# Routed feature parts: the 64-row half of a chosen tile is turned once and copied to both partition halves by ScalarE

## What was changed

TensorE no longer makes the third product of a chosen tile: the last 64 features stand in PSUM once, in partitions 0 to 63. ScalarE, which copied a half's two tiles with one instruction, uses three where chosen tiles are among them: one for the pieces of 128 features (and the fixed tile, if there is one), and two that read the same 64 partitions of PSUM and write them to the lower and the upper 64 partitions of SBUF.

```diff
                 for c in range(PIECES[bank]):
-                    lo, width, times = columns(bank, g, 2 * h + j)[c]
+                    lo, width, _ = columns(bank, g, 2 * h + j)[c]
                     lo += W_IN[bank] * (2 * h + j)
                     at = 128 * (PIECES[bank] * j + c)
                     last = nc.tensor.transpose(psT[n % 4][0:width, at:at + 128], xb[G % ROWBUFS][:, lo:lo + width], ident[:])
-                    if times == 2:
-                        last = nc.tensor.matmul(psT[n % 4][width:2 * width, at:at + 128], xb[G % ROWBUFS][:, lo:lo + width],
-                                                ident[:], start=True, stop=True)
...
+            def by_tile(a):
+                return a.rearrange("p (j c m) -> p j c m", j=2, c=2)
...
-                last = nc.scalar.activation(xT[n % 4][:, 0:2 * each], psT[n % 4][:, 0:2 * each], ACT.Copy)
+                src, dst = psT[n % 4], xT[n % 4]
+                doubled = [j for j in range(2) if columns(bank, g, 2 * h + j)[-1][2] == 2]
+                if not doubled:
+                    last = nc.scalar.activation(dst[:, 0:2 * each], src[:, 0:2 * each], ACT.Copy)
+                elif len(doubled) == 1:
+                    nc.scalar.activation(dst[:, 0:384], src[:, 0:384], ACT.Copy)
+                    for upper in range(2):
+                        last = nc.scalar.activation(dst[64 * upper:64 * upper + 64, 384:512], src[0:64, 384:512], ACT.Copy)
+                else:
+                    nc.scalar.activation(by_tile(dst[:])[:, :, 0, :], by_tile(src[:])[:, :, 0, :], ACT.Copy)
+                    for upper in range(2):
+                        last = nc.scalar.activation(by_tile(dst[64 * upper:64 * upper + 64])[:, :, 1, :],
+                                                    by_tile(src[0:64])[:, :, 1, :], ACT.Copy)
                 last.then_inc(t_sb, 1)
```

## The program it belongs to

```python
logits_fk = jnp.einsum('bsd,nd->bsn', x @ W_fk + b_fk, emb_fk_n)
w_fk, _ = topk_sparsify(jax.nn.softmax(logits_fk, axis=-1), K)        # K = 4
all_h = jnp.einsum('bsd,ndr->bsnr', x, f_know)     # f_know: 128 x 192 x 128
h = jnp.einsum('bsnr,bsn->bsr', all_h, w_fk)
all_out = jnp.einsum('bsr,nrd->bsnd', h, r_know)   # r_know: 128 x 128 x 192
out = jnp.einsum('bsnd,bsn->bsd', all_out, w_rk)
```

## Baseline

| | before |
|---|---|
| time, median of 3 runs | 1205.1 us (1200.69 to 1206.36) |
| the profiled execution: time, span | 1204.12 us, 1202.4 us |
| TensorE matmul busy | 809.1 us, 67% of the span |
| ScalarE busy | 288.4 us, 24% |
| VectorE busy | 582.9 us, 48% |
| mean granted TensorE clock | 0.809 of full speed |
| DMA over the span | 241.63 MB, 201 GB/s |

### Its profile

How to read it: one execution, slowest core, us unless ns; L and a number is a source line. 1 busy time by engine, 2 the same in 40 slices (tenths; PEclk the granted TensorE clock), 3 DMA queues, 4 the chain that set the end, 5 groups by cost and what they waited for, 6 DMA issues and landing times. The chain is left out here.

```text
span 1202.4 us, 22840 instructions
## 1 busy us (share of the span) xinstructions
PE 809.1 (67%) x8857; PEld 480.8 (40%) x8857; DVE 582.9 (48%) x1522; ACT 288.4 (24%) x510; POOL 236.7 (20%) x238
## 2 busy tenths in 40 slices
PE   6991996431899996742499868765662178966663
PEld 2451762221677765521245434332331056333232
DVE  7643338987699974888211112232225423322222
ACT  1121334210477771201212211111111123100000
POOL 5001000000111100176000445375704400000000
PEclk8995998785799997765689979876765577988886
DMA  9014020003930000852488899998992289999994
GB/s 308 21 24 102 1 28 26 0 0 85 423 142 2 2 2 17 288 233 69 156 290 262 267 384 392 333 337 262 337 283 81 78 238 381 412 425 428 427 393 96
DMA packets 137898, 241.63 MB, mean 201 GB/s; under 512 B 34688, under 2 KB 108576, under 8 KB 132160
## 3 DMA queue, kind: packets, MB, share of 16 engines
q1 hardware_dynamic: 92160, 191.77, 44.3%
q10 hardware_dynamic: 37696, 32.43, 8.2%
q0 software_dynamic: 7936, 16.00, 4.3%
HBM read 185.75 MB, written 54.39 MB: 200 GB/s over the span
## 5 line engine op out<-in xcount | busy, mean ns | idle before, releaser
L1871 DVE COPY rd_yb<-psO 128x256 f32<-128x256 f32 (+1 forms) x112 | 55.0, 491 | 253.9 <-PE psO L1749 107.9
L1819 ACT ACTIVATE rd_xT<-psT 128x512 f32<-128x512 f32 (+1 forms) x112 | 53.2, 489 | 274.7 <-issue 106.9
L1708 PE MATMUL psT<-keep_ident,keep_h_all 128*128 128x128 f32 x336 | 76.5, 333 | 42.1 <-DMA keep_h_all<-x_slots 30.2
L1651 POOL DMA_INDIRECT rd_got<-f_slots,keep_pos x48 | 47.0, 980 | 137.0 <-DMA f_slots<-rd_yb 122.9
L1708 PEld LDWEIGHTS psT<-keep_ident,keep_h_all 128*128 128x128 f32 x336 | 37.7, 154 | 78.9 <-DMA keep_h_all<-x_slots 31.1
L1123 POOL DMA_INDIRECT x_slots<-keep_oT_all,keep_pos x48 | 47.7, 994 | 84.2 <-DVE keep_pos L1458 69.9
L1651 POOL DMA_INDIRECT rd_got<-r_slots,keep_pos x48 | 49.5, 1031 | 65.5 <-DVE keep_oT_all L1907 40.6
L2096 PE MATMUL pss<-w_s,hT_s 128*32 128x192 f32 x768 | 40.3, 366 | 24.2 <-DMA w_s<-in_slot_w 24.2
L914 PE MATMUL psY<-S,mix 128*96 128x288 f32 x192 | 54.7, 438 | 0.4 <-DVE GX L1039 0.4
L1123 POOL DMA_INDIRECT g_slots<-keep_xT_all,keep_pos x48 | 47.0, 978 | 34.9 <-DVE keep_xT_all L1882 20.9
L2209 DVE COPY hrow_s<-pss 128x384 f32<-128x384 f32 x32 | 16.4, 553 | 76.5 <-PE pss L2076 76.5
(11 more groups left out here) (358 smaller groups left out, 1696.2 us busy)
## 6 DMA issues: line engine op xcount, KB each, us to landing
w_s<-in_slot_w SPq DMA_DIRECT2D x32, 2304.0 KB, 29.2
rd_wd<-in_f_know SPq DMA_DIRECT2D x124, 96.0 KB
rd_wd<-in_r_know SPq DMA_DIRECT2D x124, 96.0 KB
x_slots<-zeros SPq DMA_DIRECT2D x12, 896.0 KB, 11.9
keep_h_all<-x_slots SPq DMA_DIRECT2D x28, 384.0 KB
r_slots<-rd_yb ACTq DMA_DIRECT2D x28, 384.0 KB
g_slots<-zeros SPq DMA_DIRECT2D x8, 896.0 KB, 21.4
f_slots<-rd_yb ACTq DMA_DIRECT2D x28, 256.0 KB
```

The source lines that it names most:

```text
L1651: nc.gpsimd.indirect_dma_start(got[bank][:, i - HT * half, k, :], None, SLOTS_OUT[bank][half], bass.IndirectOffsetOnAxis(pos[:, 2 * i + ba ...
L1708: last = nc.tensor.transpose(psT[n % 4][0:width, at:at + 128], xb[G % ROWBUFS][:, lo:lo + width], ident[:])
L1819: last = nc.scalar.activation(xT[n % 4][:, 0:2 * each], psT[n % 4][:, 0:2 * each], ACT.Copy)
L1871: op.tensor_copy(yb[G % ROWBUFS][:, cols * h:cols * h + cols], psO[n % 4][:, 0:cols]).then_inc(y_sb, 1)
```

## Forecast, written ahead of the run

The prediction took TensorE to bound the feature parts up to about 690 us and DMA transfers after. The 10 us of 28 products, less 2 to 3 us for transfers, left a 7.5 us gain: 1197.5 us, range 1190 to 1205.5.

## Measured

The kernel needs nearly the same time, 0.4% less.

The changed kernel took 1197.38 us (median of 20 runs, 1191.05 to 1204.73), the kernel before, measured beside it, 1201.92 us (20 runs, 1195.79 to 1216.59). The ratio is 0.996 with a 95% interval of 0.9943 to 0.9976: a gain of 4.8 us, between 2.9 and 6.9 us, or 0.24 to 0.57%. It is smaller than the TensorE time that was taken out, 48 products of 0.36 us or 17.3 us.

What follows compares the result with a forecast made beforehand.

Steps and rivals of the forecast that it cites:

- The price of a product: In both feature parts, each of the 48 removed products holds TensorE for 0.36 us, from its start to the next.
- What limits the parts: Feature parts: TensorE nearly without pause up to about 690 us, DMA 0.85 to 0.87 busy; then DMA share 1.02 to 766.
- The 2 to 3 us taken off the 10 us for the transfers: Part 0: 28 products before 690 us give 10 us, less 2 to 3 for fitting the same transfers into less time.
- The 20 products behind 690 us, counted as none or 1 us: Where DMA is saturated, their 7 us of TensorE time mostly lengthen a wait for a load; none or 1 us counted.
- What ends the feature parts earlier should pass to the end: After the feature parts: gathers, restore parts and all that follows wait for them, so the 7.5 us left should carry through.
- ScalarE, "I expect no wait": Feature parts: two more copies per half cost ScalarE an estimated 0.6 us; 1.5 us of slack covers it, no wait.
- The way to the other side: Feature parts: transfers set the pace, TensorE's pauses lower its clock, about 1209 us; slower by over 0.5% had chance 0.08.

Runs made afterwards that it cites:

- light transfers: A quarter of each chosen feature matrix and, in part 1, of the fixed restore matrices loaded: 1195.56 us on the kernel before, 1190.00 us on the changed kernel.
- few issues: On top of light transfers, 3 of a full group's 8 chosen loads issued from part 0's eighth group to part 1's end: kernel before 1191.62 us, changed kernel 1175.87 us.

## Afterwards

### Why the forecast landed in its range, and which of its terms failed

**The outcome.** The change took 48 products out of TensorE's stream and gained 4.8 us (2.9 to 6.9) of 1201.92. The forecast was 1197.5 us and the time 1197.38, but that they meet so closely is luck. The forecast started from 1205.1 us, the median of three runs and 3.2 us too high, and the gain of 7.6 us that it stood for was 2.8 us too large, just above the interval; the two errors cancel. The largest chance, 0.55, stood on a gain of over 0.5%; the measured 0.4% lies below, though its interval reaches 0.57%.

**The main cause.** About 17 us of TensorE work went, and about a quarter of it came through. What held the rest back is the number of loads of chosen matrices, which SyncE and ScalarE issue one at a time, and not their bytes alone. The runs that show it come in pairs, the same edit without and with the change. With a quarter of the bytes of the chosen matrices the change gained 4.3 us, with the fixed restore matrices cut as well 5.6 us, but with five of a full group's eight chosen loads not issued on top of that it gained 15.8 us. By the scatter of their runs these gaps are good to an estimated 3 us each, so the last is clear of the others. How the number of loads acts is read from the traces: with light transfers and the change SyncE took 5.23 us for a group's loads where TensorE took 4.44 us for its products, and with few issues SyncE kept up. When TensorE is done sooner, it runs into waits for the loads of these streams or for a copy behind them, and its clock falls to the half level.

**The price of a product: right.** The forecast took 0.36 us from one start to the next. A full-clock group has two of them. Before, a group takes 5.16 us, from one copy of VectorE to the same copy a group later:

```profile
633.29 0.42 DVE L1871 COPY rd_yb<-psO 128x256 f32<-128x256 f32 x1 [3.32 <-PE psO L1749]
...
638.45 0.42 DVE L1871 COPY rd_yb<-psO 128x256 f32<-128x256 f32 x1 [3.32 <-PE psO L1749]
```

After, 4.44 us:

```profile
618.59 0.42 DVE L1883 COPY rd_yb<-psO 128x256 f32<-128x256 f32 x1 [2.68 <-PE psO L1746]
...
623.03 0.42 DVE L1883 COPY rd_yb<-psO 128x256 f32<-128x256 f32 x1 [2.59 <-PE psO L1746]
```

The difference, 0.72 us, is two times 0.36.

**What limits the parts: only half right.** From a TensorE almost without a pause and DMA engines 0.87 busy the forecast took part 0 to be bound by TensorE, with the transfers' bytes as the next limit. It left out SyncE. In the kernel before SyncE issues a group's loads like this (line 1667 loads token rows):

```profile
628.56 4.43 SPq L1622 DMA_DIRECT2D rd_wd<-in_f_know  x5
633.04 0.42 SPq L1667 DMA_DIRECT2D keep_h_all<-x_slots  x1
634.00 5.28 SPq L1622 DMA_DIRECT2D rd_wd<-in_f_know  x5
639.33 0.44 SPq L1667 DMA_DIRECT2D keep_h_all<-x_slots  x1
```

That is 5.4 us from 628.56 to 634.00, without a wait for TensorE, for a group that TensorE needed 5.16 us for. Over the whole part SyncE still waited 9.9 us for TensorE, so it did not set the pace yet; but the next limit lay right beside the old one. The Trainium skill, "Perfetto Trace Analysis", What "DMA-bound" means, lists a sequencer that is solid with DMA issues beside the DMA engines themselves. The rows of this case agree in part: with light transfers and the change SyncE waited for TensorE only 6.2 us of part 0's 70.1, but of some 0.8 us a load the issue itself is 0.33 us, and reading the matrix's number into a register is 0.27 us.

**The 2 to 3 us taken off the 10 us for the transfers: mis-sized, and with the wrong reason.** The loss was about 5 us of the 10, twice the size. It isn't bytes: with the bytes of the chosen loads cut to a quarter, part 0 at a DMA share of 0.64, the gain stayed at 4.3 us.

**The 20 products behind 690 us, counted as none or 1 us: borne out at full size.** The change left part 1 no shorter (94.7 and 96.6 us in the traces). The reason given, saturated DMA engines, does not suffice: with chosen and fixed matrices cut to a quarter and the share at 0.78, part 1 was still only 1.9 us shorter.

**"What ends the feature parts earlier should pass to the end": not seen at full size.** No trace at full size shows the feature parts shorter. Both together took 175.3 us in the kernel before and 170.8 with the third product put back into the changed kernel; without the product they took 176.2 us in the changed kernel, 175.3 with ScalarE's one old copy, and 174.9 with part 0's copies on VectorE. One trace differs from another by as much as the gain, so where in the kernel the 4.8 us come out is not shown. The restore parts, in which the change leaves every instruction as it was, took 145.5 and 143.9 us with the product and 140.1, 141.2 and 143.0 without.

**ScalarE, "I expect no wait": wrong, but not by the copies it counted.** The two further copies cost nothing: alone, with the third product kept, they left the time at 0.9995 (0.9962 to 1.0028) of the kernel before, and leaving them out beside the removed product gave 0.9956, no better than the whole change. Yet TensorE waited 2.6 us for copies in part 0, since a copy can stand behind three load issues, 4.38 us in one case; with the product gone and the one old copy it still waited 1.6 us. Moving part 0's copies to VectorE took these waits away and gained nothing (0.9971, 0.9939 to 1.0003): TensorE then waited 8.3 us for loads.

**The way to the other side was half seen.** The forecast named pauses that lower the clock, with a time of 1209 us. The clock did fall: mean 0.91 to 0.84 in part 0 and 0.89 to 0.75 in part 1, which is why TensorE's busy time in the two parts fell by 5.2 us only. The other traces at full size agree for part 1: 0.86 with the product put back, 0.78 and 0.75 in the two further ones without it. The lower clock did not turn the gain into a loss; that it largely fills time in which TensorE would wait anyway is our reading, which no run tests.

**What stays open.** Loads were left out only on top of the light transfers, not at full size, and a load that isn't issued also leaves the queues and can't be waited for; so it is shown that the number of loads matters and that their bytes alone don't, but not how much of it is the instruction streams and how much the queues behind them. Nor is it shown which of SyncE and ScalarE holds more, or what keeps part 1 with few issues from giving all of its 24 products back in the trace. Each trace is one execution, and the runs' medians are the safer ground.

### What to carry to other kernels

Before pricing what a faster engine gains, add up for one period of the loop what every in-order stream does, the DMA issues of SyncE and ScalarE included: here TensorE needed 5.16 us a group and SyncE 5.2 to 5.4, so 0.7 us less of TensorE could not all come through. Where such a stream is as long as the engine that you speed up, try fewer loads before smaller ones. And look at the granted clock beside the busy time: an engine that does less work at half the clock looks as busy as before.

### What the runs showed of the hardware that was not expected

- Issuing a load of a chosen matrix is not cheap: five of them took 4.43 and 5.28 us of SyncE's stream in part 0 of the kernel before. Of one load's 0.8 us or so, the issue takes 0.33 us at the median and the reading of the matrix's number 0.27 us. In part 1 of the changed kernel, with GpSimd's gathers under way, five took 8.27 us, and 4.41 us of that was a single issue; what held it isn't shown. The columns behind the count are least, median and most, in ns:

```profile
L1621 SPq TENSOR_LOAD <-keep_eid x248: 260/271/1446, 585.4 to 898.6; - x124
L1622 SPq DMA_DIRECT2D rd_wd<-in_f_know x124: 332/333/4407, 586.1 to 747.9; - x124
689.48 8.27 SPq L1622 DMA_DIRECT2D rd_wd<-in_f_know  x5
```

- Cutting those loads to a quarter of their rows hardly sped up their issue: summed over part 0 without the change, 66 took 54.9 us of SyncE at full size and 60 took 48.0 us with light transfers, 0.83 and 0.80 us each. The issue alone, in the kernel before with light transfers:

```profile
L1624 SPq DMA_DIRECT2D rd_wd<-in_f_know x124: 315/316/1262, 592.0 to 748.2; - x124
```

- ScalarE's copy of 64 partitions by 256 elements takes nearly as long as that of 128 partitions, 374 and 383 ns at the median; halving the partitions saved 9 ns. In the changed kernel:

```profile
L1830 ACT ACTIVATE rd_xT<-psT x40: 365/374/376, 613.0 to 755.3; 64x256 f32<-64x256 f32 x40
L1828 ACT ACTIVATE rd_xT<-psT x20: 378/383/384, 612.8 to 754.7; 128x256 f32<-128x256 f32 x20
```
